# Lookups spread between gathers, six sums of the first layer moved ahead, the last product by tiles, stores in two parts

### Which function is being tuned?

```
def _rgcn_conv(x, src, dst, etype, W, root, b):
    seg = dst * num_rel + etype
    sums = segment_sum(x[src], seg, num_segments=num_nodes * num_rel)
    cnt = segment_sum(ones, seg, num_segments=num_nodes * num_rel)
    mean = (sums / maximum(cnt, 1.0)[:, None]).reshape(num_nodes, num_rel, -1)
    return einsum('nri,rio->no', mean, W) + x @ root + b

h = relu(_rgcn_conv(x, src, dst, edge_type_8, W1, root1, b1))
x = _layernorm(x + _rgcn_conv(h, src, dst, edge_type_8, W2, root2, b2), axis=-1)
```

### What does the change do?

Six of the ten tiles of layer 1's last gathered sums (SOONER) run in the first half of the root product, steps 3 to 9; the other four stay in MEAN1. The 40 lookups of scales, until now 5 behind each of three relations and 25 in a row after the first five gathers of the averaged relation, go one behind each tile's gathers in four relations. Stores of y, of h and of the output are split into 112 and 13 rows. The first prepared tile in a root product comes up to three steps ahead (EARLY). ReLU and its transposes run a step earlier. The last product takes the tiles one by one: left half, right half, and the gathered sum onto the same accumulators, so that VectorE adds once; ScalarE applies the norm to all tiles but the last.

```diff
@@ -62,9 +62,10 @@
     THIRD = R * PLAIN
     OVERS = THIRD + T
     NSPLIT = 4
+    EARLY = 3
+    SOONER = 6
     NRAW = 5
     AHEAD = 2
-    LOOKUPS = 5
     EVEN, PARTS = 112, 2
     assert min(ROWS) > EVEN
     assert PLAIN % NSPLIT == 0 and all(n * T % NRAW == 0 for n in TILES)
...
+        def first_of(g, t):
+
+            if isinstance(g, int) and g == R - 2:
+                return behind(g) + SOONER * TILES[R - 1] + tiles(g) * t
+            if isinstance(g, int) and g == R - 1 and t < SOONER:
+                return behind(R - 2) + tiles(g) * t
+            return behind(g) + tiles(g) * t
+
         def tile_range(g, t):
-            return range(tiles(g) * t, tiles(g) * (t + 1))
+            start = first_of(g, t) - behind(g) if isinstance(g, int) else tiles(g) * t
+            return range(start, start + tiles(g))
...
+        def order_of(g, t):
+
+            if isinstance(g, int) and g == R - 2:
+                return T * g + SOONER + t
+            if isinstance(g, int) and g == R - 1 and t < SOONER:
+                return T * (R - 2) + t
+            return T * g + t
...
+        def sooner_sums(s):
+            return [("sum", R - 1, R - 1, t) for t in range(SOONER) if s == 3 + (T - 4) * t // (SOONER - 1)]
+
         def averaging(g, n):
 
             def actions(s):
-                todo = [("average", g, 0, s - T)] if s >= T else []
+                todo = [("average", g, 0, s - T)] if s >= T else sooner_sums(s) if g < R else []
                 if s > T:
                     todo.append(("turn", n, None, s - T - 1))
                 return todo
...
-        def last_sums(g):
-            first, steps = (5, 13) if g < R else (4, 11)
-            return lambda s: [("sum", g, R - 1, t) for t in range(T) if s == first + steps * t // (T - 1)]
-
-        def sums_behind(g, s):
-            return sum(len(last_sums(g)(n)) for n in range(s))
+        def last_sums(s):
+            return [("sum", R - 1, R - 1, t) for t in range(SOONER, T) if s == 4 + 3 * (t - SOONER)]
+
+        def sums_behind(sums, s):
+            return sum(len(sums(n)) for n in range(s))
 
         def completing(s):
 
-            turn = [("turn", 1, None, T - 1)] if s == 0 else [("turn", 2, None, s - T - 2)] if s > T + 1 else []
-            return last_sums(R - 1)(s) + turn
+            turn = [("turn", 1, None, T - 1)] if s == 0 else [("turn", 2, None, s - T - 1)] if s > T else []
+            return last_sums(s) + turn
...
         def last_turns(s):
-            return [("turn", 2, None, T - 2 + s)] if s < 2 else []
+            return [("turn", 2, None, T - 1)] if s == 0 else []
 
         def finishing(s):
 
-            return ([("turn", 3, None, T - 1)] if s == 0 else []) + last_sums(2 * R - 1)(s)
-
-        SPILL_STEP = (2, 2)
+            turn = [("turn", 3, None, T - 1)] if s == 0 else []
+            return turn + [("sum", 2 * R - 1, R - 1, t) for t in finished(s)]
+
+        SPILL_STEP = (2, 0)
+        LEAD = 2
+
+        def last_part(s):
+
+            if s < LEAD:
+                return 0, s
+            s -= LEAD
+            if s < 2 * (T - LEAD):
+                return (1, s // 2) if s % 2 == 0 else (0, s // 2 + LEAD)
+            return 1, s - (T - LEAD)
+
+        def last_parts(t):
+            return [s for s in range(STEPS) if last_part(s)[1] == t]
+
+        def last_pair(t):
+
+            return (prod[:, 2:4, 0:HALF], agg[:, 0, :, 0:HALF], agg[:, 1, :, 0:HALF], prod[:, 0:2, 0:HALF])[t % 4]
+
+        def finished(s):
+            return [t for t in range(T) if last_parts(t)[1] == s]
...
                 sp.wait_ge(y_staged, STEPS * yc + s + 1)
-                sp.dma_start(y[bass.ds(r * N + t * NT, ROWS[t]), h * HALF:(h + 1) * HALF],
-                             y_stage[0:ROWS[t], s % BANKS, :]).then_inc(y_stored[s % BANKS], 16)
+                for rows in parts_of(t):
+                    sp.dma_start(y[bass.ds(r * N + t * NT + rows.start, rows.stop - rows.start),
+                                   h * HALF:(h + 1) * HALF],
+                                 y_stage[rows, s % BANKS, :]).then_inc(y_stored[s % BANKS], 16)
...
-                sp.wait_ge(normed, t + 1)
-                sp.dma_start(out[t * NT:t * NT + ROWS[t], :], acc[0:ROWS[t], t, :]).then_inc(out_stored, 16)
-            sp.wait_ge(out_stored, 16 * T)
+                sp.wait_ge(*((normed, t + 1) if t < T - 1 else (last_normed, 1)))
+                for rows in parts_of(t):
+                    sp.dma_start(out[t * NT + rows.start:t * NT + rows.stop, :], acc[rows, t, :])\
+                        .then_inc(out_stored, 16)
+            sp.wait_ge(out_stored, 16 * PARTS * T)
...
-            def gather_relation(g, r, written=R, start=0, stop=None):
-
-                for i in range(start, stop or tiles(g) * T):
-                    gather_tile(g, r, i, written)
+            def gather_relation(g, r, written=R, lookups=None, start=0, stop=T):
+
+                for t in range(start, stop):
+                    for b in range(tiles(g)):
+                        gather_tile(g, r, t, b, written)
+                    if lookups is not None:
+                        load_scale(lookups + t)
...
-                gather_relation(r - 1, r, r + 1)
-                if r > 3:
-                    for n in range(LOOKUPS * (r - 4), LOOKUPS * (r - 3)):
-                        load_scale(n)
+                gather_relation(r - 1, r, r + 1, lookups=(r - 3) * T if r >= 3 else None)
+            wait_y(0, R - 1)
+            gather_relation(R - 1, R - 1, stop=SOONER)
             pool.wait_ge(x_copied, 16)
-            gather_relation(R - 2, 0, 1, 0, NRAW)
-            for n in range(LOOKUPS * (R - 5), T * BLOCKS):
-                load_scale(n)
-            gather_relation(R - 2, 0, 1, NRAW)
+            gather_relation(R - 2, 0, 1)
             gather_spilled(0, R - 1)
-            wait_y(0, R - 1)
-            gather_relation(R - 1, R - 1)
+            gather_relation(R - 1, R - 1, start=SOONER)
...
-            matrix(MEAN2, None, None, finishing, more=False, spilled=(1, 2 * R - 1), ahead=True, high_at=0,
-                   after=lambda s: deviation(s - T - 1) if s > T else None)
-            deviation(T - 1)
+            def norm(t):
+                act.wait_ge(norm_ready, t + 1)
+                act.activation(acc[:, t, :], acc[:, t, :], ACT.Identity, bias=shift[:, t % 2, :],
+                               scale=std[:, t % 2, 1:2]).then_inc(normed, 1)
+
+            last = 2 * R - 1
+            high_of_unit(MEAN2, 1)
+            high_of_turn(3, T - 1)
+            high_spilled(1, last)
+            bucket(last, 0)
+            for t in range(T):
+                if t + 1 < T:
+                    bucket(last, t + 1)
+                deviation(t)
+                if t + 1 < T:
+                    norm(t)
...
+            def last_step(s):
+                h, t = last_part(s)
+                if t == 0:
+                    unit_ready(MEAN2, h)
+                if h == 0:
+                    pe.wait_ge(h_low_ready, 2 * T * 3 + 2 * t + 2)
+                if t == 0:
+                    pe.wait_ge(root_kept, 3 * STEPS - 1 + h)
+                elif h == 0 and t < 3:
+                    pe.wait_ge(bucket_added, 2 + T * (2 * R - 2) + T - 2 + t)
+                elif h == 0 and t == 3:
+                    pe.wait_ge(h_low_ready, 2 * T * 4)
+                elif h == 0:
+                    pe.wait_ge(bucket_added, 2 + T * (2 * R - 1) + t - 3)
+                product(MEAN2, h, t, last_pair(t)[:, h, :], open_ended=True).then_inc(prod_done, 1)
...
+            def bucket(g, t, onto=None):
 
                 par = t % 2
-                pe.wait_ge(bucket_added, T * g + t + 1)
-                pe.wait_ge(one_hot_ready, T * g + t + 1)
+                if onto is None:
+                    pe.wait_ge(bucket_added, order_of(g, t) + 1)
+                to = agg[:, par, :, 0:HALF] if onto is None else onto
+                pe.wait_ge(one_hot_ready, order_of(g, t) + 1)
                 for b, i in enumerate(tile_range(g, t)):
                     pe.wait_ge(low_ready, NRAW + behind(g) + i + 1)
 
                     parts = (g_high,) if folded(g, b) else (g_high, g_low)
                     for part in parts:
                         for c in range(2):
-                            mm = pe.matmul(agg[:, par, c, 0:HALF], one_hot[:, par, b, :],
+                            mm = pe.matmul(to[:, c, :], one_hot[:, par, b, :],
                                            part[:, split_slot(g, i), c * HALF:(c + 1) * HALF],
-                                           start=(b == 0 and part is g_high),
+                                           start=(onto is None and b == 0 and part is g_high),
                                            stop=(b == tiles(g) - 1 and part is parts[-1]), skip_group_check=True)
                     mm.then_inc(tile_used, 1)
...
-                    if keep_step and order[0][0] == s == 0:
```

(135 more changed lines are left out.)

38 lines of the change are left out of this document (20 added, 18 removed).

### Where does the old version spend its time?

The page is one execution under the profiler, slowest core; times in us unless marked ns, Lnnn a source line. Parts: engine busy times, 40 slices in busy tenths (PEclk is TensorE's granted clock), DMA queues, the critical chain, the costliest instruction groups (busy, mean ns, idle before and its releaser), DMA issues.

```text
span 1545.7 us, 23753 instructions
## 1 busy us (share of the span) xinstructions
PE 1478.3 (96%) x9044; PEld 1453.0 (94%) x9044; DVE 1006.8 (65%) x1614; ACT 569.7 (37%) x819; POOL 571.7 (37%) x457
## 2 busy tenths in 40 slices
PE   8999999999999999699988999999999999999995
PEld 8999999989999988599988999999999999999985
DVE  8899899867777764186981145444454545449796
ACT  4222111145444543064552233434343434417551
POOL 0000000246567567363730542424242424316470
PEclk9999999999999999699999999999999999999998
DMA  6452222357776665154533665646464646526353
GB/s 197 137 189 98 85 74 63 102 187 258 239 255 214 219 217 155 31 144 146 145 112 150 208 206 162 206 156 211 152 215 149 220 145 221 180 58 196 98 152 112
DMA packets 102394, 249.67 MB, mean 162 GB/s; under 512 B 12983, under 2 KB 76134, under 8 KB 102242
## 3 DMA queue, kind: packets, MB, share of 16 engines
q0 software_dynamic: 32480, 135.65, 28.8%
q1 hardware_dynamic: 69826, 112.85, 22.0%
HBM read 204.47 MB, written 65.49 MB: 175 GB/s over the span
## 4 chain that ended last, share of the span: by engine, by line
PE 76%; DVE 10%; DMA 6%; issue 5%; POOL 1%; ACT 1%; DVEq 0%; SPq 0%; ACTq 0%; POOLq 0%
PE prod L736 59%; PE agg L763 14%; DMA raw<-y,bucket_index 2%; DVE slot_hot L1253 2%; DMA acc<-in_x 2%; DVE g_low L995 1%; PE prod L727 1%; DVE keyed L1261 1%; DMA y<-acc 1%; DVE g_low L998 1%; PE agg L881 1%; DVE dst_hot L1254 1%; DMA y<-y_stage 1%; DVE key_hot L1246 1%; POOL raw L484 1%
## 5 line engine op out<-in xcount | busy, mean ns | idle before, releaser
L736 PE MATMUL prod<-w_high,h_high 128*128 128x384 f32 x2160 | 730.6, 338 | 7.0 <-issue 5.5
L736 PE MATMUL prod<-w_high,h_low 128*128 128x384 f32 x2160 | 725.3, 336 | 5.6 <-issue 5.6
L736 PE MATMUL prod<-w_low,h_high 128*128 128x384 f32 x2160 | 725.5, 336 | 4.8 <-issue 4.8
L484 POOL DMA_INDIRECT raw<-y,bucket_index x380 | 496.4, 1306 | 576.4 <-DVE g_low L998 335.0
L998 DVE TENSOR_TENSOR g_low<-raw,g_high 128x768 fp32r<-128x768 f32 x280 | 257.9, 955 | 321.9 <-ACT g_high L604 289.0
L736 PEld LDWEIGHTS prod<-w_high,h_high 128*128 128x128 f32 x2160 | 408.1, 189 | 8.7 <-issue 6.6
L736 PEld LDWEIGHTS prod<-w_low,h_high 128*128 128x128 f32 x2160 | 408.1, 189 | 7.7 <-issue 7.6
L736 PEld LDWEIGHTS prod<-w_high,h_low 128*128 128x128 f32 x2160 | 407.5, 189 | 5.9 <-issue 5.9
L637 ACT ACTIVATE y_stage<-prod 128x384 f32<-128x384 f32 x280 | 137.9, 493 | 688.9 <-PE prod L736 627.6
L604 ACT ACTIVATE g_high<-raw 128x768 fp32r<-128x768 f32 x300 | 240.6, 840 | 154.9 <-PE agg L763 96.1
L763 PE MATMUL agg<-g_high,one_hot 128*128 128x384 f32 x760 | 202.9, 348 | 20.6 <-DVE g_low L998 15.5
(11 more groups left out here) (143 smaller groups left out, 746.9 us busy)
## 6 DMA issues: line engine op xcount, KB each, us to landing
y<-y_stage SPq DMA_DIRECT2D x280, 187.5 KB
w_raw<-in_w_all SPq DMA_DIRECT2D x35, 1152.0 KB
raw<-y,bucket_index POOLq DMA_INDIRECT x380
y<-in_x SPq DMA_DIRECT2D x1, 3750.0 KB, 14.9
y<-acc SPq DMA_DIRECT2D x10, 375.0 KB
acc<-in_x POOLq DMA_DIRECT2D x10, 375.0 KB, 6.4
out<-acc SPq DMA_DIRECT2D x10, 375.0 KB
x_rows<-in_x SPq DMA_DIRECT2D x10, 336.0 KB
```

The costliest lines, as they stand in the source:

```text
L484: pool.indirect_dma_start(raw[:, i % NRAW, :], None, y[0:written * N, :], bass.IndirectOffsetOnAxis(ap=bucket_index[:, at_column:at_column ...
L736: mm = pe.matmul(prod[:, bank, 0:HALF], left[:, k, t * P:(t + 1) * P], right[:, h, k, :], start=(k == 0 and left is h_high and right is w_ ...
```

### How long did it take before?

| what | before |
|---|---|
| median time of 3 runs | 1546.25 us (1545.13 to 1549.32) |
| profiled execution: time, span | 1547.56 us, 1545.7 us |
| TensorE matmul busy | 1478.3 us, 96% |
| VectorE busy | 1006.8 us, 65% |
| ScalarE busy, GpSimd busy | 569.7 us, 571.7 us |
| mean granted TensorE clock | 0.982 |
| last issue of an output store | 1535.4 us |

### Did it help?

The kernel now needs 3.7% less time.

The changed kernel takes 1489.46 us (median of 8 runs, 1484.96 to 1496.29), the kernel before 1546.84 us (8 runs). The ratio is 0.9633, with a 95% interval of 0.9611 to 0.9654: 57.4 us faster, where 37 were forecast, and under the stated range. The profiled execution has a span of 1490.7 us; the mean granted clock of TensorE went from 0.982 to 0.996.

A forecast was written before the change was run, and what follows sets the result against it. TensorE was taken to bound the kernel, leaving only idle stretches and the tail to win: 24.7 + 2 + 6 - 4 + 2 + 3 + 3 = 36.7 us, so 1509.5 us, range 1500 to 1523.

The forecast's parts named there:

- The hole in layer 1's root product: ROOT1: eleven products take 59.1 us against 34.3 because GpSimd issues 25 lookups in a row; spreading frees 24.7, plus 2 slow clock.
- the sum's term for the stores: Behind the last norm: stores not bunched, and split, take 6 to 7 us instead of 10.4, a gain of 4.
- The last product: VectorE loses two adds and each tile's norm, so TensorE ends 3 us earlier; 1 us off for whole tiles' longer chain.
- The early sums: MEAN1: four sums instead of ten cut 9.4 idle us, mostly on split rows, to 3, winning 6; 4 paid back.
- the charge of 4 us: ROOT1: six early sums cost 4 us; gathers need the last stored y, VectorE needs 6.2 us a tile against TensorE's 5.6.
- The first averaged tile of layer 2: ROOT2: preparing the first tile earlier is worth 2 us.
- The strongest way to slower: Lookups ahead of the next gather in 40 tiles, unhidden by five row buffers, add 52 us, giving 1561; slower 0.04.

### Why the direction was right and the size was not

**Two things make most of the gain, the run of lookups and the rate of the stores, and the forecast priced the second at a fraction of its worth.** Forecast were 36.7 us less, measured 57.4. With the lookups moved alone the kernel before took 1524.6 us instead of 1548.1 (22 to 24 us less); with its stores cut into 112 and 13 rows alone it took 1532.7 instead of 1548.5 (16 us less). Put back to whole stores, the changed kernel took 1511.6 us instead of 1489.5 (19 to 22 us more). Together they are some 38 to 46 of the 57 us.

**The hole in layer 1's root product was read rightly.** The forecast took 24.7 us of lost TensorE time, plus 2 us at the low clock, to come from 25 lookups that GpSimd issued in a row. With the lookups spread and nothing else changed, the eleven products behind the last relation's sums took 34.34 us instead of 59.1, and TensorE stood 26.3 us ahead at their end. With all 40 in one run they took 74.5 us. What the forecast left out is small: some 4 us were lost again on the way to the end, and the kernel gained 22 to 24.

**The step that failed is the sum's term for the stores: 4 us, all of it in the tail.** The forecast named the cut of the stores only behind the last norm, with 6 to 7 us for the last store. The kernel with the stores cut and nothing else gained 16 us, 6.1 of them in the tail, and in the changed kernel the tail came down to 3.1 us. A store of 125 rows kept 0.27 to 0.29 of the DMA engines busy, at 97 to 115 GB/s; the pair of 112 and 13 rows reached 0.9. That it is the rows and not the number of transfers is shown by the changed kernel with stores of 115 and 10 rows, 1512.6 us, as slow as with whole stores. The pages of the profile count 7,200 more packets under 512 B with 112 and 13 rows than with 125 (20183 - 12983), 24 for each of the 300 stores, and 3,000 more with 115 and 10 (15983 - 12983), 10 for each.

The Trainium skill, DMA: Bandwidth & Descriptors, section Why a DMA increments its semaphore by 16 and not by 1, says that a transfer is dealt to the largest number of engines up to 16 that divides its slowest dimension on both sides: 5 for 125 and 115 rows, 16 for 112, 13 for 13 and 10 for 10. By that rule the trace agrees: 5 of 16 is 0.31, near the shares measured, and with one small packet for each engine and transfer 16 + 13 - 5 is 24 and 5 + 10 - 5 is 10.

**Where else the stores act.** Each y that is gathered is stored first, and so is h between the layers. The forecast gave these places nothing. With the stores cut alone the profiled execution won 5.8 us before layer 1's last product (MEAN1) and nothing at the border between the layers (1.5 us longer); this border counts only once the rest is faster. Put back to whole stores, the changed kernel took 8.9 us longer from the start of MEAN1 to the first sums of layer 2, with the ten stores of h 19.6 us on the chain and a wait of 3.7 us for staged y. The spans of these two profiled executions differ by 17.7 us: besides these 8.9 us, 3.9 up to the start of MEAN1, 1.7 in layer 2 and 3.2 in the tail.

**The last product was mis-sized too.** The forecast gave 3 us for TensorE and took 1 off for the chain on whole tiles. By the traces, from the second product of this stage to TensorE's last matmul it was 90.4 us before and 85.3 after, a gain of 5.1; from there to the end of the last norm it was 6.0 us before and 3.5 after, a gain of 2.5 and not a loss. VectorE was busy for 49.6 of the 52 us from 1478 to 1530 before and lagged behind the products, which the forecast had not taken into the tail. No run made this change alone, so the 7.6 us are read from the two traces and not tried.

**The early sums were read in part wrongly.** Forecast were 6 us won in MEAN1 and 4 paid back, net 2, with MEAN1's 9.4 idle us put mostly down to the rows of its sums. TensorE's waits in MEAN1 before (720 to 830) say otherwise:

```profile
PE prod L727 <- DVE h_low L971: 4.3, 2, 2.5
PE prod L727 <- ACT acc L621: 2.6, 2, 1.3
PE prod L736 <- DVE h_low L971: 1.4, 1, 1.4
PE agg L763 <- DVE g_low L995: 0.9, 2, 0.5
```

Only 0.9 us lie at the sums' rows, 8.3 at the turns (the transposes behind ReLU). For 5.7 of these TensorE waits for VectorE, which splits the sums' rows between them, so the sums may stand behind that; no run parts it. After the change MEAN1 leaves TensorE idle for 0.24 us, so some 9 us were won there; the half of the root product that takes the six sums leaves 0.9, so the charge of 4 us was too high. Without the early sums, and with the turns a step later again, the changed kernel took 1496.3 us instead of 1489.5, 3.6 to 6.8 us more within intervals that overlap, and the turns waited 6.3 us for VectorE. Which of the two moves won that is not shown.

**The first averaged tile of layer 2**, prepared three steps ahead, was forecast at 2 us. From the end of the eleven products at the head of layer 2's root product to the next product it was 4.6 us before and is 1.8 after: 2.9 us, by the traces.

**The strongest way to slower did not come about**: the forecast feared 52 us if lookups between the gathers aren't hidden. With no lookups behind the relations of layer 1 their sums ended at 590.7 us, with fifteen in groups of five at 599.3, and with forty spread between the gathers, all else as before, at 597.7. So forty spread lookups cost some 7 us against none, by one execution each, and less than the fifteen in groups.

**What stays open** is how lookups on GpSimd hold TensorE back. The trace of the kernel before shows the coincidence only: TensorE kept its pace for some 9 us of the run, then it issued one or two matmuls for each lookup (19 beside 12 lookups from 620 to 640), while the granted clock fell to 0.50 (the level of 1.2 GHz) in that stretch, and no packet of the instruction queues was recorded between 612 and 640. Here are that stretch (length, PE, PEld, DVE, ACT, POOL, clock, DMA, GB/s), the queue that moves from 612 to 618, which is the lookups' alone, and the next instruction packet, in 640 to 650:

```profile
620.00:640.00 20.00, 8.10 (x19) 5.62 (x20) 0.87 (x2) 0.00 (x0) 11.99 (x12) 0.50 0.02 0
...
q0 software_dynamic: 128, 0.00, 1.6%
...
q14 instruction: 1, 0.01, 0.3%
```

The three kernels with a run of lookups show one thing more: the stop came 75, 76 and 78 matmuls behind the last sum, with 25 lookups, with 40, and with 25 and the stores cut, though the run had begun 9.1, 13.5 and 9.5 us before. Where TensorE stops goes with its own program, and how long it stays held back with the lookups.

The Trainium skill, Runtime: NRT & Kernel Launch, section Instruction fetch mechanics, says that an engine's sequencer fetches its code by a DMA queue of its own, block by block; code that comes late would fit the place of the stop and the missing packets, but no run here shows that. Nor was it tried whether a run of other indirect transfers does the same.

### What carries over to other kernels?

Look at the rows of every transfer, not at its bytes: a store of 125 rows ran at less than half the rate of 112 + 13 rows (0.28 of the DMA engines busy against up to 0.9), and in a kernel that gathers what it has just stored this counts far from the stores themselves. A price that is worked out for one place of a change (the tail) has to be asked of all the other places where the same change acts. Where TensorE waits for nothing that the profile shows, look at what GpSimd issues in the same microseconds, and break long runs of tiny indirect transfers up between other work.

### What did the runs show of the hardware that was not expected?

- The DMA share in the tail was 0.27 to 0.29 with 125 rows in one transfer and 0.31 with 115 and 10, against slices of up to 0.9 with 112 and 13 rows; the two slow cuts gave 1511.6 and 1512.6 us, the fast one 1489.5.
- A run of lookups, 128 single numbers each, holds TensorE back although the DMA engines are nearly idle (share 0.02, 0 GB/s from 620 to 640). The stop begins 75 to 78 matmuls behind the last sum, 9 to 13 us into the run, costs about 1 us for each lookup more (15.4 us for 15), and ends some 4 us after the last one.
- A lookup behind each tile's two gathers doesn't stop TensorE in this way: issue waits were 0.2 us in the changed kernel. With the lookups alone moved they were 4.0 us in five waits (0.8 in one at the sums before), all at sums and none in the root product.
